# A decoder layer on eight cores: order of the loads and queues, and the first half of the narrow rounding's finish on GpSimd

### What is the reference?

```python
def reference(x, itok_S_0_31, ctx_1024, L0_attn_WQ, ..., L0_ffn_s_in_down):
    # attention: 16 heads of 64; values are scaled by the DIAGONAL of attn
    Q = jnp.einsum('bse,ned->nbsd', inputs, WQ)
    K = jnp.einsum('bse,ned->nbsd', inputs, WK)
    scores = jnp.triu(jnp.einsum('nbsd,nbSd->nbsS', K, Q) / jnp.sqrt(jnp.float32(d)))
    scores = jnp.where(scores == 0, jnp.finfo(jnp.float32).min, scores)
    attn = jax.nn.softmax(scores, axis=-1)
    v_down = jnp.einsum('nbss,nbsd->nbsd', attn, jnp.einsum('bse,ned->nbsd', inputs, WV_down))
    attn_out = inputs + jnp.mean(jnp.einsum('nbsd,nde->nbse', v_down, WV_up), axis=0)
...
    # layer-indexed linear: w = ctx_1024[itok_S_0_31]
    xattn_out = jnp.einsum('bsd,sod->bso', x, w)
...
    # feed-forward, x, weights and hidden each rounded to 4-bit values by blocks of 16
    gate_out = nvfp4_linear(x, gate_w, s_in[0])
    up_out = nvfp4_linear(x, up_w, s_in[0])
    hidden = jax.nn.silu(gate_out) * up_out
    return nvfp4_linear(hidden, down_w, s_in_down[0])
...
    x = x + attention(layernorm(x)); x = x + xattn(layernorm(x)); x = x + ffn(layernorm(x))
```

### What was edited?

Five things. The four key/query groups are issued each one place earlier, ahead of gate, up and down. GpSimd clips and rescales the first 512 columns of the NARROW hidden tensor (`hidden_finish(0)`), and VectorE only the second; the multiplication of the inverses by a constant moves from GpSimd to VectorE. On VectorE the rounding of WIDE (`hidden_round`) is apart from clip and rescale (`hidden_finish`), both roundings first. After NARROW's gate and up products TensorE makes 10 products that nobody reads, instead of 6. The lists of GpSimd, ScalarE, TensorE and VectorE are reordered, in the attention stage above all.

```diff
@@ -221,8 +221,9 @@
...
         h_y_ready, h_m_full, hq_done = by_half("h_y_ready"), by_half("h_m_full"), by_half("hq_done")
-        h_sq_done, h_sum, h_rounded = sem("h_sq_done"), sem("h_sum"), sem("h_rounded")
-        up_copied, h_inv_ready, h_inv_scaled = sem("up_copied"), sem("h_inv_ready"), sem("h_inv_scaled")
+        h_sq_done, h_sum, h_rounded = sem("h_sq_done"), sem("h_sum"), by_half("h_rounded")
+        h_clipped, hq_first = sem("h_clipped"), sem("hq_first")
+        up_copied, h_inv_ready = sem("up_copied"), sem("h_inv_ready")
         hqT_full, hqT_ready, down_full, out_ready = by_half("hqT_full"), by_half("hqT_ready"), by_half("down_full"), by_half("out_ready")
...
@@ -312,12 +313,12 @@
...
             load_wkq(0)
+            load_wkq(1)
             load_ffn(0, gate_w, E)
-            load_wkq(1)
+            load_wkq(2)
             load_ffn(1, up_w, E)
-            load_wkq(2)
+            load_wkq(3)
             load_ffn(2, down_w, I)
-            load_wkq(3)
             sp.dma_start(wv_raw[:], wv_down).then_inc(wv_in, 16)
...
@@ -441,12 +442,8 @@
...
-            def hidden_inverses():
+            def hidden_quotients(j):
                 pool.wait_ge(h_inv_ready, 1)
-                nc.gpsimd.tensor_scalar(h_s[:, NARROW, 1], h_s[:, NARROW, 1], col(R_H), None, ALU.mult).then_inc(h_inv_scaled, 1)
-
-            def hidden_quotients(j):
-                pool.wait_ge(h_inv_scaled, 1)
                 nb = slice(j * NB_H // 2, (j + 1) * NB_H // 2)
...
@@ -457,7 +454,18 @@
...
                 pool.wait_ge(h_sum, j + 1)
-                nc.gpsimd.tensor_tensor(h_q[:, NARROW, half_cols(j)], h_y_pool[:, half_cols(j)], h_m[:, NARROW, half_cols(j)], ALU.subtract).then_inc(h_rounded, 1)
+                nc.gpsimd.tensor_tensor(h_q[:, NARROW, half_cols(j)], h_y_pool[:, half_cols(j)], h_m[:, NARROW, half_cols(j)], ALU.subtract).then_inc(h_rounded[NARROW], 1)
+
+            def hidden_finish(j):
+
+                q = h_q[:, NARROW, half_cols(j)]
+                nb = slice(j * NB_H // 2, (j + 1) * NB_H // 2)
+                pool.wait_ge(h_rounded[NARROW], j + 1)
+                nc.gpsimd.tensor_scalar(q, q, FP4_MAX, -FP4_MAX, ALU.min, ALU.max).then_inc(h_clipped, 1)
+                pool.wait_ge(h_clipped, j + 1)
+                q = q.rearrange("p (n k i) -> p n k i", k=BLOCK // 2, i=2)
+                s8 = h_s8[:, NARROW, nb].unsqueeze(2).to_broadcast([P, NB_H // 2, BLOCK // 2, 2])
+                nc.gpsimd.tensor_tensor(q, q, s8, ALU.mult).then_inc(hq_first, 1)
...
@@ -466,22 +474,22 @@
...
             rows_of_heads()
+            triangle()
+            head_selector()
             find_layers()
...
             products(0)
+            weight_quotient(0)
+            weight_quotient(1)
+            products(1)
+            products(2)
             attention_residual(0)
-            triangle()
-            weight_quotient(0)
-            products(1)
-            weight_quotient(1)
-            head_selector()
-            products(2)
+            products(3)
             weight_round(0)
-            products(3)
             weight_round(1)
             weight_quotient(2)
+            attention_residual(1)
             weight_quotient(3)
-            attention_residual(1)
             weight_round(2)
...
@@ -494,12 +502,12 @@
...
             hidden_product(1)
-            hidden_inverses()
             hidden_quotients(0)
...
             hidden_add(0)
+            hidden_subtract(0)
             hidden_add(1)
-            hidden_subtract(0)
+            hidden_finish(0)
             hidden_subtract(1)
...
@@ -604,27 +612,27 @@
...
             project(0)
+            copy_head_rows()
             project(1)
             project(2)
-            copy_head_rows()
             project(3)
...
             copy_scores(NARROW, 0, sc_ps[0])
+            project(5)
             weight_magic(0)
-            project(5)
             project(6)
+            weight_magic(1)
+            project(7)
+            copy_scores(WIDE, 0, sc_ps[0])
             exps(NARROW, 0)
-            copy_scores(WIDE, 0, sc_ps[0])
-            project(7)
-            weight_magic(1)
-            copy_value(0)
             copy_scores(NARROW, 1, sc_ps[1])
             copy_diagonal()
+            copy_value(0)
             exps(WIDE, 0)
+            exps(NARROW, 1)
+            copy_scores(WIDE, 1, sc_ps[1])
             copy_value(1)
-            exps(NARROW, 1)
             diagonal_exp(NARROW)
-            copy_scores(WIDE, 1, sc_ps[1])
             weight_magic(2)
...
@@ -642,10 +650,10 @@
...
             weight_magic(5)
-            sum_squares(1, WIDE)
+            load_silu()
             sum_squares(2, NARROW)
             centre(2, NARROW)
-            load_silu()
+            sum_squares(1, WIDE)
             x_magic(NARROW)
...
@@ -832,7 +840,10 @@
...
             def transpose_hidden(h, j, part=0):
-                pe.wait_ge(hq_done[h], j + part + 1)
+                if (h, j) == (NARROW, 0):
+                    pe.wait_ge(hq_first, 1)
+                else:
+                    pe.wait_ge(hq_done[h], j + part + 1 - h)
                 if h == NARROW:
...
@@ -865,8 +876,8 @@
...
             project(2)
+            project(3)
             spread_maxima(0)
-            project(3)
             project(4)
...
@@ -874,14 +885,14 @@
...
             scores(WIDE, 0, sc_ps[0], (t_ready[NARROW], 1))
-            value(0)
             scores(NARROW, 1, sc_ps[1], (masks_ready, 1))
             diagonal()
+            value(0)
+            transpose_diagonal()
             value(1)
-            transpose_diagonal()
             spread_maxima(2)
+            scores(WIDE, 1, sc_ps[1], (t_ready[NARROW], 2))
             value(2)
-            scores(WIDE, 1, sc_ps[1], (t_ready[NARROW], 2))
             scores(WIDE, 2, sc_ps[0], (t_ready[WIDE], 1))
...
@@ -904,7 +915,7 @@
...
             gate_up(NARROW, 1)
-            hold_after_narrow(6)
+            hold_after_narrow(10)
             transpose_x(WIDE)
...
@@ -912,8 +923,8 @@
...
             transpose_hidden(NARROW, 1)
+            down(NARROW, 0)
             transpose_hidden(WIDE, 0)
-            down(NARROW, 0)
             down(NARROW, 1)
...
@@ -1101,28 +1112,28 @@
...
                 block_scales(h_s[:, h, 0], h_small[h][:, 0], h_small[h][:, 1], h_s[:, h, 1], h_s8[:, h], col(SC_H))
-                ins = nc.vector.reciprocal(h_s[:, h, 1], h_small[h][:, 0])
+                step(nc.vector.reciprocal(h_s[:, h, 1], h_small[h][:, 0]))
                 if h == NARROW:
-                    ins.then_inc(h_inv_ready, 1)
-                else:
-                    step(ins)
+                    nc.vector.tensor_scalar(h_s[:, h, 1], h_s[:, h, 1], col(R_H), None, ALU.mult).then_inc(h_inv_ready, 1)
...
-            def hidden_round(h, j):
+            def hidden_round(j):
+
                 cols = half_cols(j)
-                if h == NARROW:
-                    dve.wait_ge(h_rounded, j + 1)
-                else:
-                    dve.wait_ge(h_m_full[h], j + 1)
-                    step(round_square(h_q[:, h, cols], h_m[:, h, cols], h_y[h][:, cols]))
-                for c in parts_of(h, j):
-                    q = h_q[:, h, c.start * P:c.stop * P]
-                    step(clip(q))
-                    rescale(q, h_s8[:, h, c.start * P // BLOCK:c.stop * P // BLOCK]).then_inc(hq_done[h], 1)
+                dve.wait_ge(h_m_full[WIDE], j + 1)
+                round_square(h_q[:, WIDE, cols], h_m[:, WIDE, cols], h_y[WIDE][:, cols]).then_inc(h_rounded[WIDE], 1)
+
+            def hidden_finish(h, j, part=0):
+
+                dve.wait_ge(h_rounded[h], j + 1)
+                c = parts_of(h, j)[part]
+                q = h_q[:, h, c.start * P:c.stop * P]
+                step(clip(q))
+                rescale(q, h_s8[:, h, c.start * P // BLOCK:c.stop * P // BLOCK]).then_inc(hq_done[h], 1)
...
@@ -1135,8 +1146,8 @@
...
             weight_scales(0)
+            weight_amax(1)
             input_scales()
-            weight_amax(1)
             softmax(NARROW, 0, sc_ps[0])
...
@@ -1151,16 +1162,16 @@
...
             scale_values(NARROW, 1)
+            shift_diagonal(WIDE)
             weight_finish(0)
             weight_finish(1)
-            shift_diagonal(WIDE)
             add_attention(NARROW)
...
             scale_values(WIDE, 0)
+            scale_values(WIDE, 1)
             pick_layers(NARROW, 1)
-            scale_values(WIDE, 1)
             output_scales()
...
@@ -1186,10 +1197,12 @@
...
             hidden_quotients(WIDE, 1)
-            hidden_round(WIDE, 0)
-            hidden_round(NARROW, 0)
-            hidden_round(NARROW, 1)
-            hidden_round(WIDE, 1)
+            hidden_round(0)
+            hidden_round(1)
+            hidden_finish(NARROW, 1)
+            hidden_finish(WIDE, 0)
+            hidden_finish(WIDE, 1)
+            hidden_finish(WIDE, 1, 1)
             add_ffn(NARROW)
...

```

### What does the profiler show before the change?

One profiled execution on the slowest core, in us unless ns is written; L12 is line 12 of the kernel. 1 busy time (PEld: TensorE's weight loads), 2 busy tenths in 40 slices (PEclk: granted clock), 3 DMA queues, 4 the chain that ended last, 5 costly groups with the idle time before them and its releaser, 6 DMA issues.

```text
span 105.7 us, 1435 instructions; the slowest of 8 cores (99.3 to 105.7 us)
## 1 busy us (share of the span) xinstructions
PE 90.9 (86%) x464; PEld 68.9 (65%) x464; DVE 78.5 (74%) x172; ACT 59.7 (56%) x143; POOL 63.3 (60%) x91
## 2 busy tenths in 40 slices
PE   2979398999999999996896999999998839977790
PEld 2958186778776585764565888888883513867450
DVE  0457818959999689998997991408977698899951
ACT  4012216258999999998999911907216622824440
POOL 6410440497995999479702699963993822895000
PEclk9999888888888888888888888888888875788888
DMA  2899999999998000000009130000910500000002
GB/s 40 178 254 298 338 260 332 330 343 360 313 301 322 12 3 3 0 6 0 0 16 182 25 75 0 0 6 0 174 25 0 99 0 0 0 0 3 0 20 79
DMA packets 8359, 11.62 MB, mean 110 GB/s; under 512 B 6560, under 2 KB 6816, under 8 KB 7456
## 3 DMA queue, kind: packets, MB, share of 16 engines
q1 hardware_dynamic: 8352, 11.54, 38.5%
HBM read 9.70 MB, written 0.26 MB: 94 GB/s over the span
## 4 chain that ended last, share of the span: by engine, by line
PE 58%; DVE 18%; DMA 14%; ACT 2%; SPq 2%; issue 2%; POOL 1%; DVEq 0%; POOLq 0%
PE pair L675 16%; PE pair L804 16%; DMA wkq_raw<-wkq 14%; PE pair L721 7%; PE pair L785 6%; PE pair L831 3%; PE pair L723 3%; PE pair L772 3%; DVE t_wide L1013 2%; DVE pair L1080 2%; DVE pair L1113 1%; DVE t_wide L1081 1%; DVE h_s L1100 1%; DVE vT L1048 1%; DVE row_min L968 1%
## 5 line engine op out<-in xcount | busy, mean ns | idle before, releaser
L675 PE MATMUL pair<-xnT,wkq_raw 128*128 128x256 f32 x64 | 17.4, 427 | 2.1 <-DMA wkq_raw<-wkq 2.0
L804 PE MATMUL pair<-ctx_sb,wkq_raw 128*128 128x256 f32 x64 | 17.4, 438 | 0.0
L675 PEld LDWEIGHTS pair<-xnT,wkq_raw 128*128 128x128 f32 x64 | 13.2, 214 | 5.2 <-DMA wkq_raw<-wkq 2.9
L425 POOL TENSOR_TENSOR w_y<-w_y,w_m 128x512 f32<-128x512 f32 x12 | 13.6, 1157 | 4.2 <-ACT w_m L568 4.2
L420 POOL TENSOR_TENSOR w_y<-ffn_raw,w_s 128x512 f32<-128x512 f32 x12 | 12.4, 1061 | 5.7 <-DVE w_s L996 5.4
L804 PEld LDWEIGHTS pair<-ctx_sb,wkq_raw 128*128 128x128 f32 x64 | 14.0, 222 | 2.6
L430 POOL TENSOR_TENSOR ffn_raw<-w_y,w_m 128x512 bf16<-128x512 f32 x12 | 13.6, 1155 | 0.0
L517 ACT ACTIVATE kq<-pair 128x512 f32<-128x512 f32 x8 | 4.8, 596 | 10.7 <-PE pair L675 10.7
L785 PE MATMUL pair<-wo_sb,vT 128*128 128x256 f32 x32 | 9.1, 443 | 1.4 <-DVE vT L1048 1.4
L859 PEld LDWEIGHTS pair<-ident 128*128 128x128 f32 x56 | 7.9, 224 | 2.7 <-DVE pair L1113 1.4
L859 PE MATMUL pair<-ident 128*128 128x128 f32 x56 | 8.2, 311 | 1.6 <-DVE pair L1113 1.2
(11 more groups left out here) (160 smaller groups left out, 182.0 us busy)
## 6 DMA issues: line engine op xcount, KB each, us to landing
wkq_raw<-wkq SPq DMA_DIRECT2D x4, 512.0 KB, 12.9
ctx_sb<-ctx_t SPq DMA_DIRECT2D x2, 1024.0 KB, 27.4
ffn_raw<-gate_w SPq DMA_DIRECT2D x1, 1024.0 KB, 9.3
ffn_raw<-up_w SPq DMA_DIRECT2D x1, 1024.0 KB, 13.6
ffn_raw<-down_w SPq DMA_DIRECT2D x1, 1024.0 KB, 17.3
wv_raw<-wv_down SPq DMA_DIRECT2D x1, 1024.0 KB, 20.1
wo_sb<-wv_up SPq DMA_DIRECT2D x1, 1024.0 KB, 22.3
x_all<-x SPq DMA_DIRECT2D x1, 258.0 KB, 3.1
```

The source lines that it names most:

```text
L425: nc.gpsimd.tensor_tensor(y, y, m, ALU.add).then_inc(w_sum, 1)
L675: m = nc.tensor.matmul(dst, w[:, c], xnT[:, c], start=(c == 0), stop=(c == EC - 1))
L804: m = nc.tensor.matmul(y_ps[h], picked[:, h, c, l], ctx_sb[:, l, c], start=(l == 0 and c == 0), stop=(l == L - 1 and c == EC - 1))
```

### What were the times without the change?

| what | before |
|---|---|
| time, median of 3 runs | 107.36 us (107.25 to 108.39) |
| the profiled execution: its time / its span | 107.49 us / 105.7 us (core 5) |
| span and granted clock, core 0 | 99.7 us, 0.977 |
| span and granted clock, core 2 | 104.3 us, 0.824 |
| span and granted clock, core 5 | 105.7 us, 0.822 |
| busy share of PE, DVE, ACT, POOL | 86%, 74%, 56%, 60% |
| chain that ended last, by engine | PE 58%, DVE 18%, DMA 14%, ACT 2% |

### What was predicted before the run?

TensorE, VectorE and ScalarE were taken as nearly full in the attention stage, VectorE as serial at the end. 1.8 + 0.6 = 2.4 us off 107.4 gave 105.0, called 105.2 as GpSimd may be late; range 103.9 to 107.0 us.

### What happened to the run time?

Faster: a run takes 1.0% less time than it did.

The changed kernel took 105.97 us, median of 6 runs (105.59 to 107.12), against 107.40 us for the kernel before (107.09 to 108.39, 6 runs): a ratio of 0.990, 95% interval 0.985 to 0.994. Measured again, it took 106.00 us beside 107.27 us, again a ratio of 0.990 (0.983 to 0.996). Ratios with an interval count only fast runs, in which no half of the chip was longer than the other at a lower clock, so they can differ a little from the quotient of two medians (0.987 here), and on one chip such runs were so few that medians of all runs are compared there, without an interval.

A forecast was written before the change was run, and what follows sets the result against it.

The forecast's parts named there:

- the front: Attention stage: key/query groups loaded earlier close TensorE's waits of 1.75 and 0.27 us; 1.8 us expected at the attention weights.
- the 0.6 us of the last stage: End of the kernel, VectorE serial: clip and rescale moved to GpSimd were counted as 0.6 us of time.
- VectorE's saved 0.7 us: Last stage: clip and rescale of the first narrow half, 0.28 and 0.42 us, leave VectorE's list.
- nothing counted: Wide gate and up: extra unread products may hold the clock, but VectorE waits only 0.20 us and multiplies inverses; no gain.
- The rival: TensorE, its gaps closed, is granted 0.08 less clock on the slow cores: 3.1 us lost, about 108.1 us; slower, chance 0.04.

### Why was the prediction right in direction and front, and short at the end?

Forecast were 105.2 us and a gain of 2.2 us; the change gave 105.97 us for 107.40, a gain of 1.4 us, inside the range of 103.9 to 107.0. The main cause of the gain is that TensorE no longer waits for key/query weights in the attention stage: the layer-indexed products start 1.8 us earlier on the slowest core (56.61 us for 58.39). What is missing from the forecast is the last stage, which gained 0.06 us on that core in place of 0.6.

**Right: the front.** The forecast was 1.8 us from two closed waits of TensorE for key/query weights (1.75 and 0.27 us), handed on whole by the layer-indexed products. Loads and lists alone took off 1.64 us (106.45 us beside 108.09), and those products started at 56.5 us in the median of the cores, for 58.0 in the four cores of the kernel before that ran at a granted clock of 0.81. From there to the addition behind them it is 21.6 us before and after on the cores at 0.81, so the gain was handed on whole. From the first projection to those products it was 50.1 to 50.8 us before and is 48.4 to 48.7 us in the changed kernel, which is 1.7 to 2.4 us less; but the first projection itself started at 7.3 to 8.3 us in that execution, for 7.3 to 7.6, and that takes some of it back. The forecast also named the condition: gate lands later, and its maximum must still be followed by projections. That was more than a detail. With the new load order and nothing else the kernel took 108.78 us beside 108.09: TensorE waited 0.6 to 2.0 us for gate's maximum instead. With the product that spreads this maximum moved behind the fourth projection as well, the layer-indexed products started 1.4 us earlier than before, but the time fell by only 0.5 us (106.81 us beside 107.27). The new lists without the new loads gained nothing (ratio 1.007). So loads and lists are needed together; what each list is worth was not taken apart. Of ScalarE's list the forecast said that it takes the seventh projection ahead of the first exponentials; it is the copy of the eighth that moved, and with the old list TensorE waits 0.43 us for ScalarE there.

**Missed: the 0.6 us of the last stage.** The step that failed was counting VectorE's saved 0.7 us as 0.6 us of time because GpSimd would be ready. GpSimd was ready: VectorE's last rescale comes 6.65 us after the wide quotients for 7.33. What was left out is TensorE, which does the transposes and down products behind it. It had sat idle for 2.1 us and, on four of eight cores in one execution and five in another, was granted half the clock for the next three microseconds, over the very transposes and products that the new order had pushed together. On those cores the stage took 8.7 to 8.9 us, against 8.78 before; on the others 8.3. With that pause filled by seven more unread products the stage took 8.3 us on every core and the kernel 105.26 us, beside 106.00 unfilled and 107.27 before. That pause and the drop behind it are the main cause of what was missing: 0.7 us of time, of which 0.45 us show in the longest span.

**Half right: "nothing counted" for the extra unread products and the moved multiplication.** These edits were put at no gain, because VectorE was seen to wait only 0.20 us for the wide gate and up products. That was half of it: it had waited 0.33 us just before, for the first of them. The clock did hold through wide gate and up (0.81 on all cores, for 0.63 at 85 to 90 us on the slowest core before), and they took 2.3 us for 3.5. Where VectorE does not wait for them, the stretch from the addition behind the layer-indexed products to the wide quotients is 13.7 us; on the slowest core before it was 14.3. So the held clock is worth up to 0.6 us, and the multiplication of the inverses on VectorE took 0.3 us of it back: the stretch is 14.0 us on every core of the changed kernel. With 6 unread products in place of 10 it was 14.0 us too in the one execution profiled, where the clock fell on one core and only late in those products; with the last stage alone, also at 6, a core that lost it over all of them took 14.4. But a wide gate and up that ends sooner also lengthened TensorE's pause behind it from 1.24 to 2.13 us on core 5, and both edits were priced only where they stood.

**The rival did not come.** A lower clock for a fuller TensorE was feared: mean granted clocks of the slow cores are 0.82 before and 0.82 to 0.83 after. In the first profiled executions four cores were at that level before and eight after, but the kernel before had all eight there in 15 of 19 runs on one chip, and the slowest core had it in every run.

**Open.** By the spans the slowest core gained 1.7 to 2.0 us, by the time 1.3 to 1.4. The time less the longest span is 1.8 us in the median of the kernel before's runs; in the changed kernel's it was 2.1 us, up to 2.9, in the first six and 1.8 in the four measured again. With the pause filled it is 1.9. What lies in those tenths no row shows. Nor does any run show why, on one chip, loads and lists alone gave 1.64 us and the change with 6 unread products 1.96, while the whole change gave 1.27 on the other.

In short, the chain that carried the change was: weights in time, and lists under which TensorE does not wait for gate instead, 1.8 us on the slowest core; 0.3 us ahead of the wide quotients that was not counted; and a last stage whose 0.5 us came only where TensorE's clock held.

### What carries over to other kernels?

Moving a load forward moves another back: look for the first instruction of a fixed list that needs the one now later, and move it too, or the wait only changes its name. When an engine is relieved at the end of a kernel, follow the work behind it and ask at what clock TensorE will run it; a pause just ahead of the last products can cost what the relief brought. When a wait is priced from a trace, add up all the waits for the same producer, not only the last one. A timed maximum over eight cores takes a gain only when every core has it.

### What did the runs show of the hardware?

**A pause, then half the clock.** In the changed kernel TensorE ran at 0.81, stood idle for 2.1 us and then ran at 0.50, the lower level, for about three microseconds, while it was already busy again. With the idle time cut to 0.26 us the clock stayed at 0.81 on all eight cores. A pause of this length does not always do it: all eight cores of the changed kernel had 2.1 us, and the clock fell on four of them in one execution and on five in the other. What tells them apart is open. In the kernel with loads and lists alone the late drop came on cores 4 and 6 alone, and there the idle time was 1.83 us, on the six others 0.5 to 1.2 us; it cost 0.16 us on core 6 (8.94 us for the last stage, 8.78 on the others) and nothing on core 4, since VectorE was the later engine. The drop ahead of the wide gate and up products goes the same way. On core 5 of the kernel before, TensorE was idle for 1.46 us in front of the wide transposes and had 0.63 at 85 to 90 us; with four more unread products, which leave 0.39 us, it had 0.81 there on all eight cores. That pause does not always do it either: the whole change with 6 unread products had 1.45 us of it, and on cores 0 to 3, the ones at 0.81, the clock fell on core 1 alone. The kernel before, core 5:

```profile
86.55 0.30 PE L811 MATMUL pair<-ident_b,x_q 128*128 128x128 bf16 x2 [1.46 <-DVE x_q L1013]
```

The Trainium skill, "TensorE: Matmul & The Clock Gate", section "What's actually happening", says that the throttled state is the default and activity releases it. Where the clock fell, the trace agrees: 0.50 behind the pause, and 0.81 again about three microseconds later, through which TensorE was nearly always busy.

**The 0.81 goes by pairs of cores.** In the profiled execution of the last stage alone, cores 0 to 3 had it and 4 to 7 had not, 5 us shorter; before the change cores 2 to 5 had it, and 0, 1, 6 and 7 had not (0.949 to 0.983). In one run of the changed kernel cores 0 and 1 alone had not (0.967 both). In no run do the two cores of a pair (0 and 1, 2 and 3, 4 and 5, 6 and 7) differ in this. In the last stage alone (columns: span, mean granted clock):

```profile
core 2: 105.5 us, clock 0.824
core 3: 105.6 us, clock 0.814
core 4: 100.2 us, clock 0.966
core 5: 99.6 us, clock 0.983
```

**The 0.81 can also begin early.** With the load order and the one moved product, cores 4 and 5, again a pair, were at 0.81 from 9 us on, while the six others had 1.00 until 11 us. They took 8.7 us for 32 products that took 7.7 elsewhere (7.9 on core 7), and had spans of 105.1 and 106.2 us for 103.4 to 104.0. Why those two is not shown.
